# Turning attention probabilities with VectorE blocks and DMA instead of TensorE transposes

**Trace summary.** The page is one execution under the profiler, slowest core; times in us unless marked ns, Lnnn a source line. Parts: engine busy times, 40 slices in busy tenths (PEclk is TensorE's granted clock), DMA queues, the critical chain, the costliest instruction groups (busy, mean ns, idle before and its releaser), DMA issues.

```text
span 2198.3 us, 42496 instructions; the slowest of 8 cores (2185.3 to 2198.3 us)
## 1 busy us (share of the span) xinstructions
PE 2097.0 (95%) x14290; PEld 1361.7 (62%) x14290; DVE 1438.8 (65%) x2341; ACT 650.3 (30%) x1479; POOL 233.8 (11%) x120
## 2 busy tenths in 40 slices
PE   0799899999999999999999999999999999999999
PEld 0344475746685476854768567764868558675485
DVE  2697776757766567665676678675767567674455
ACT  4872140403231231402314033221404024130240
POOL 2006711002100100001000021001100011000100
PEclk9999999999999999999999999999999999999999
DMA  9999577864757536673366757576557825575134
GB/s 306 305 202 280 168 202 207 234 210 123 214 161 216 171 118 180 195 229 104 117 182 193 227 144 190 166 223 197 156 157 212 257 62 173 161 228 165 39 102 144
DMA packets 188287, 402.44 MB, mean 183 GB/s; under 512 B 17648, under 2 KB 122224, under 8 KB 169456
## 3 DMA queue, kind: packets, MB, share of 16 engines
q1 hardware_dynamic: 185344, 385.42, 58.4%
q0 software_dynamic: 1872, 12.06, 2.9%
q10 hardware_dynamic: 864, 2.24, 0.4%
HBM read 347.75 MB, written 60.29 MB: 186 GB/s over the span
## 4 chain that ended last, share of the span: by engine, by line
PE 86%; DMA 7%; DVE 3%; SPq 2%; issue 1%; ACT 1%; DVEq 0%; ACTq 0%
PE pA L924 23%; PE pA L1016 15%; PE pY L924 10%; PE pY L1016 9%; PE pA L1046 5%; PE pA L1064 5%; PE pA L1078 5%; PE pY L1094 3%; DMA big<-w2s 3%; PE pY L1128 3%; PE pA L1128 2%; PE pA L900 2%; DMA big<-w1t 2%; PE pA L974 1%; PE pA L883 1%
## 5 line engine op out<-in xcount | busy, mean ns | idle before, releaser
L1740 ACT ACTIVATE s<-pA,b_sb 128x256 f32<-128x256 f32 x720 | 302.3, 471 | 670.3 <-PE pA L924 665.3
L1016 PE MATMUL pA<-big,hb 128*128 128x512 fp8e4 x1568 | 350.5, 379 | 1.7 <-DMA big<-w2s 1.5
L1366 DVE TENSOR_TENSOR hb<-pY,s 128x512 bf16<-128x512 f32 x240 | 165.1, 688 | 156.5 <-ACT s L1740 61.6
L1016 PEld LDWEIGHTS pA<-big,hb 128*128 128x128 bf16 x1568 | 153.2, 98 | 175.2 <-issue 2.9
L924 PE MATMUL pA<-rg 128*128 128x256 f16 x1920 | 232.1, 273 | 3.2 <-DMA rg<-w1q 3.0
L924 PEld LDWEIGHTS pA<-rg 128*128 128x128 fp8e4 x1920 | 187.6, 98 | 32.0 <-issue 3.9
L924 PE MATMUL pA<-big,rg 128*128 128x256 f16 x1536 | 179.4, 273 | 1.2 <-DVE big L1267 1.2
L1860 POOL TENSOR_TENSOR big<-big,b2h 128x1024 f32<-128x1024 f32 x32 | 75.5, 2364 | 932.7 <-DVE xm L1213 922.2
L1684 ACT ACTIVATE lnv<-mv,eps_t 128x1 f32<-128x1 f32 x96 | 28.2, 294 | 468.0 <-DVE mv L1188 468.0
L924 PEld LDWEIGHTS pA<-big,rg 128*128 128x128 fp8e4 x1536 | 150.2, 98 | 20.2 <-issue 1.3
L924 PE MATMUL pA<-xa,rg 128*128 128x256 f16 x1344 | 157.2, 273 | 1.5 <-DMA xa<-lnx 1.5
(11 more groups left out here) (158 smaller groups left out, 2844.2 us busy)
## 6 DMA issues: line engine op xcount, KB each, us to landing
big<-w2s SPq DMA_DIRECT2D x64, 1024.0 KB, 7.2
rg<-w1b SPq DMA_DIRECT2D x360, 128.0 KB, 4.2
rg<-w1q SPq DMA_DIRECT2D x120, 384.0 KB, 4.9
big<-w2d SPq DMA_DIRECT2D x26, 1024.0 KB, 5.4
big<-w2d SPq DMA_DIRECT2D x26, 768.0 KB, 6.3
big<-w2t SPq DMA_DIRECT2D x16, 1024.0 KB, 11.8
rg<-w1q SPq DMA_DIRECT2D x120, 128.0 KB, 3.2
big<-w2s SPq DMA_DIRECT2D x30, 512.0 KB, 5.5
```

What stands on the lines that cost most here:

```text
L1016: m = e.matmul(ps[b][:], lhs[:, fc, :], W2S_(n % 3, fc), start=(fc == 0 and name in OPENS), stop=(fc == 15), skip_group_check=True)
L1366: e.tensor_tensor(h, ps[b][:].rearrange("p (s t) -> p s t", s=2), extra, ALU.add).then_inc(free[b], 1)
L1740: m = e.activation(dst[:, s], pA[b][:, s * 256:(s + 1) * 256], func, bias=b1_sb[:, fc:fc + 1])
```

**Old kernel.**

| | before |
|---|---|
| median of 3 runs | 2,200.32 us |
| the profiled execution, its time | 2,199.9 us |
| the profiled execution, its span | 2,198.3 us |
| spans of the 8 cores | 2,185.3 to 2,198.3 us |
| PE busy | 2,097.0 us, 95% |
| PE weight load (PEld) busy | 1,361.7 us, 62% |
| VectorE (DVE) busy | 1,438.8 us, 65% |
| ScalarE (ACT) busy | 650.3 us, 30% |
| GpSimd (POOL) busy | 233.8 us, 11% |
| PE's share of the chain that ended last | 86% |
| DMA's share of that chain | 7% |
| moved by DMA | 402.44 MB |
| granted TensorE clock, mean of each core | 0.996 to 0.998 |

**Reference program.**

```python
x = x + 0.5 * ffn(layernorm(x))
x = x + attn(layernorm(x))
x = x + 0.5 * ffn(layernorm(x))

def attn(x, w_q, w_k, w_v):          # x: (16, 2048, 1024)
    q, k, v = x @ w_q, x @ w_k, x @ w_v
    s = where(causal, q @ k.T / sqrt(1024), -inf)
    return softmax(s, axis=-1) @ v

def ffn(x, W1, b1, W2, b2):          # W1: (4096, 1024), ternary after quantizing
    return relu(x @ quantize(W1).T + b1) @ quantize(W2).T + b2
```

**Patch.** The transposes on TensorE, the copies out of PSUM and 24 filler matmuls ahead of the outputs of unit 4 are taken out. VectorE turns each tile's probabilities in blocks of 32x32 into `PB_` (step T), the sync queue stores them in device memory (also step T) and loads them back with the blocks exchanged (step U), into the place of `P_`. A block of weights for the output matmuls is then every `nj`-th element of a row.

```diff
 STEPS = (
-    QUERIES + "S1 S2 S3 B0 V1 V2 A2 B1 V3 V4 A3 B2 V5 T0 B3 V6 T1 V7 O0 R0 T2 O1 T3 O2 X0 O3",
...
-    QUERIES + "B0 A2 V1 B1 V2 S1 V3 A3 V4 B2 S2 V5 V6 B3 S3 T0 V7 T1 R0 O0 T2 O1 T3 O2 X0 O3",
+    QUERIES + "S1 S2 S3 T0 B0 V1 T1 V2 A2 T2 U0 B1 V3 T3 U1 V4 A3 B2 U2 V5 B3 U3 V6 V7 R0 O0 O1 O2 X0 O3",
...
+    QUERIES + "B0 A2 V1 T0 B1 V2 S1 U0 V3 A3 V4 B2 S2 T1 V5 V6 U1 B3 S3 T2 V7 T3 U2 R0 O0 U3 O1 O2 X0 O3",
 )
-LAST = ("Q0 Q1 Q2 Q3 Q4 Q5 Q6 Q7 V0 S0 V1 V2 S1 V3 V4 S2 V5 V6 S3 T0 V7 T1 "
-        "O0 A0 T2 B0 O1 A1 P0 T3 B1 O2 A2 P1 B2 O3 A3 B3 P2 P3 X0")
+LAST = ("Q0 Q1 Q2 Q3 Q4 Q5 Q6 Q7 V0 S0 V1 V2 S1 T0 V3 V4 U0 S2 T1 V5 V6 U1 S3 T2 V7 T3 U2 "
+        "O0 U3 A0 B0 O1 A1 P0 B1 O2 A2 P1 B2 O3 A3 B3 P2 P3 X0")
...
+    pt_d = nc.dram_tensor("pt_d", [UT, 128, 2048], BF16, kind="Internal").ap()
...
-    def PT_(i, lo, hi):
+    def PB_(i, lo, hi):
         return hb[:, 12288 + i % 2 * 2048 + lo:12288 + i % 2 * 2048 + hi]
+    def PT_(i, nj, j):
+        return P_(i, 0, nj * 128).rearrange("p (q t) -> p q t", t=nj)[:, :, j]
...
# sync queue
+            def turned_out(i):
+                w = (tiles + i) * 128
+                e.wait_ge(v_pt, c * UT + i + 1)
+                e.dma_start(out=pt_d[i, :, 0:w], in_=PB_(i, 0, w)).then_inc(dPW[i % 2], 16)
+            def turned_in(i):
+                w = (tiles + i) * 128
+                e.wait_ge(dPW[i % 2], 16 * (2 * c + i // 2 + 1))
+                src = pt_d[i, :, 0:w].rearrange("(a j) (q e) -> a j q e", a=4, q=4)
+                for q in range(4):
+                    e.dma_start(out=P_(i, 0, w)[32 * q:32 * q + 32, :].rearrange("j (a e) -> j a e", a=4),
+                                in_=src[:, :, q, :].rearrange("a j e -> j a e")).then_inc(dPR[i], 16)
...
# TensorE
-            def p_transposes(i):
-                nj = p * 4 + i + 1
-                for j0 in range(0, nj, 8):
-                    b, u = open_bank(R, freeT)
-                    for j in range(j0, min(j0 + 8, nj)):
-                        if j % 4 == 0:
-                            eb, eu = exp_at[i, j // 4]
-                            e.wait_ge(freeA[eb], eu)
-                        m = e.transpose(pTb[b][:, (j - j0) * 128:(j - j0 + 1) * 128],
-                                        P_(i, j * 128, (j + 1) * 128), id_sb[:])
-                    m.then_inc(fullT[b], 1)
-                    pt_at[i, j0 // 8] = (b, u)
...
-                if c == UPS and i == 0:
-                    keep_busy(ps[b0], 24)
+                e.wait_ge(dPR[i], 64 * (c + 1))
                 for j in range(nj):
-                    if j % 8 == 0:
-                        tb, tu = pt_at[i, j // 8]
-                        e.wait_ge(freeT[tb], tu)
                     for dh, b in ((0, b0), (1, b1)):
-                        m = e.matmul(ps[b][:], PT_(i, j * 128, (j + 1) * 128),
+                        m = e.matmul(ps[b][:], PT_(i, nj, j),
                                      V_(j, dh * 512, (dh + 1) * 512), start=(j == 0), stop=(j == nj - 1))
...
# VectorE
             def probabilities(i):
                 nj = p * 4 + i + 1
-                if i >= 2:
-                    for full, b, u in banks["O", i - 2]:
-                        e.wait_ge(full[b], u)
-                for j0 in range(0, nj, 8):
-                    b, u = R.take()
-                    w = min(8, nj - j0) * 128
-                    e.wait_ge(fullT[b], u)
-                    e.tensor_copy(PT_(i, j0 * 128, j0 * 128 + w), pTb[b][:, 0:w]).then_inc(freeT[b], 1)
+                b, u = banks[i, p]
+                e.wait_ge(freeA[b], u)
+                if c > 0 or i >= 2:
+                    e.wait_ge(dPW[i % 2], 16 * (2 * c + i // 2))
+                e.transpose(PB_(i, 0, nj * 128).rearrange("p (q i t) -> p q t i", q=4, i=32),
+                            P_(i, 0, nj * 128).rearrange("p (t q j) -> p q t j", q=4, j=32)).then_inc(v_pt, 1)
```

More of the change, by code:

```diff
@@ L67 @@
 STEPS = (
-    QUERIES + "S1 S2 S3 B0 V1 V2 A2 B1 V3 V4 A3 B2 V5 T0 B3 V6 T1 V7 O0 R0 T2 O1 T3 O2 X0 O3",
-    QUERIES + "S1 B0 A2 V1 B1 V2 S2 A3 V3 B2 S3 V4 V5 B3 V6 T0 V7 T1 O0 R0 T2 O1 T3 O2 X0 O3",
-    QUERIES + "B0 A2 V1 B1 S1 V2 A3 V3 B2 S2 V4 V5 B3 S3 V6 T0 V7 T1 R0 O0 T2 O1 T3 O2 X0 O3",
-    QUERIES + "B0 A2 V1 B1 V2 S1 V3 A3 V4 B2 S2 V5 V6 B3 S3 T0 V7 T1 R0 O0 T2 O1 T3 O2 X0 O3",
-)
-FIRST = ("Q0 Q1 Q2 Q3 Q4 A0 Q5 B0 Q6 A1 Q7 V0 S0 S1 S2 S3 B1 V1 V2 A2 B2 V3 V4 A3 B3 V5 T0 V6 T1 V7 "
-         "R0 O0 T2 O1 T3 O2 X0 O3")
-LAST = ("Q0 Q1 Q2 Q3 Q4 Q5 Q6 Q7 V0 S0 V1 V2 S1 V3 V4 S2 V5 V6 S3 T0 V7 T1 "
-        "O0 A0 T2 B0 O1 A1 P0 T3 B1 O2 A2 P1 B2 O3 A3 B3 P2 P3 X0")
+    QUERIES + "S1 S2 S3 T0 B0 V1 T1 V2 A2 T2 U0 B1 V3 T3 U1 V4 A3 B2 U2 V5 B3 U3 V6 V7 R0 O0 O1 O2 X0 O3",
+    QUERIES + "S1 B0 A2 V1 T0 B1 V2 S2 T1 A3 V3 U0 B2 S3 T2 V4 U1 V5 B3 T3 U2 V6 V7 U3 R0 O0 O1 O2 X0 O3",
+    QUERIES + "B0 A2 V1 T0 B1 S1 V2 U0 A3 V3 B2 S2 T1 V4 V5 U1 B3 S3 T2 V6 V7 T3 U2 R0 O0 U3 O1 O2 X0 O3",
+    QUERIES + "B0 A2 V1 T0 B1 V2 S1 U0 V3 A3 V4 B2 S2 T1 V5 V6 U1 B3 S3 T2 V7 T3 U2 R0 O0 U3 O1 O2 X0 O3",
+)
+FIRST = ("Q0 Q1 Q2 Q3 Q4 A0 Q5 B0 Q6 A1 Q7 V0 S0 S1 S2 S3 B1 V1 T0 V2 T1 A2 B2 U0 V3 T2 V4 T3 U1 A3 B3 V5 V6 U2 V7 "
+         "U3 R0 O0 O1 O2 X0 O3")
+LAST = ("Q0 Q1 Q2 Q3 Q4 Q5 Q6 Q7 V0 S0 V1 V2 S1 T0 V3 V4 U0 S2 T1 V5 V6 U1 S3 T2 V7 T3 U2 "
+        "O0 U3 A0 B0 O1 A1 P0 B1 O2 A2 P1 B2 O3 A3 B3 P2 P3 X0")
 FREED = [0, 1, 2, 3, 11] + list(range(4, 11))
@@ L479, in build_program @@
     v_ri = SEM("v_ri")
+    v_pt = SEM("v_pt")
+    dPW = [SEM(f"dPW{i}") for i in range(2)]
+    dPR = [SEM(f"dPR{i}") for i in range(UT)]
     def place(c):
@@ L715, in attention @@
             which, cc = next_norm(c)
+            tiles = place(c) * 4 + 1
+            def turned_out(i):
[9 more added lines that the diff above has]
+                                in_=src[:, :, q, :].rearrange("a j e -> j a e")).then_inc(dPR[i], 16)
             for kind, n in steps(c):
@@ L718, in attention @@
                     A.take()
+                elif kind == "T":
+                    turned_out(n)
+                elif kind == "U":
+                    turned_in(n)
                 elif kind == "V":
@@ L1055, in attention @@
             exp_at = {}
-            pt_at = {}
             def queries(co):
@@ L1144, in attention @@
                     values(n)
-                elif kind == "T":
-                    p_transposes(n)
                 elif kind == "O":
```

**Forecast.** TensorE was taken to bound the attention stages, so its removed work and waits, 19.7 us, come off the end, less 4 us given back. Likeliest 2,185 us against 2,200.3 us before, range 2,174 to 2,207; 0.68 for faster by over 0.2%.

**After the run.** The kernel now needs 3.6% more time.

The kernel became slower: 1.036 times the time before (95% interval 1.0341 to 1.0379). Faster by 0.7% had been forecast.

A forecast was written before the change was run, and what follows sets the result against it.

The forecast's parts named there:

- the price of VectorE's block turn: On VectorE: 1.24 us per 1,024 columns, so about 42 us for 34,816 columns, 18 us more than the copies' 23.9 us.
- VectorE is 65% busy and mostly not in the chain: In the attention stages: why the 18 us added to VectorE would cost little, within the 4 us given back.
- Latency of store and load: Between exponentials and output matmuls in a long unit: 2.1 us store, up to 8.0 us load; it just fits.
- give-back: 4 us set against the gain for latency waits, tight spots on VectorE and the sync queue waiting for stores.
- What TensorE is spared: In the attention stages: 272 transposes, 15.3 us, and 24 filler matmuls of the fifth unit, 1.3 us, come off the end.
- The forecast sum of 19.7 us: Gain on TensorE: transposes 15.3 us, filler matmuls 1.3 us, and 3.1 us of transposes waiting for VectorE.
- The rival named: Output matmuls' spaced weight loads, at three times 98 ns, no longer hide: 40 us, about 2,221 us; 0.21 for slower overall.

**Why the prediction was wrong.**

**The step that failed is the price of VectorE's block turn.** It was taken from the layer norm's turn, 1.24 us for 1,024 columns, and came to 42 us for all probabilities. That turn writes the 32 elements of a block side by side; the new one writes them as many elements apart as the tile has blocks of keys, 1 to 16, so up to 32 bytes. Spaced, 1,024 columns took 4.74 us, and all turns 146.1 us. With the write put side by side alone, the turns took 41.5 us and the kernel 1.0012 of the time before (0.9977 to 1.0047), in place of 1.036. So the main cause of the loss is the spaced write of the turn: 3.5% of the time, some 77 us. The trace behind the 1.24 us was of the same instruction but of another access pattern, and the destination in the diff said so.

The Trainium skill, Advanced Engine Details and Errata, section SBUF Cachelines, says that the SBUF has 16-byte lines and that accesses which go to another line each time are penalized. That the cost stops growing at 16 bytes apart agrees with it (4.6 ns a column at 8 elements, 4.5 ns at 16). But that accesses which stay in a line cost nothing does not fit: at 3 elements apart, 6 bytes, where a line takes two or three of the elements, a turn of 384 columns took 800 ns against 557 ns side by side.

**"VectorE is 65% busy and mostly not in the chain": true, and no shelter.** The forecast priced the added time on VectorE at nothing beyond a share of 4 us. But VectorE works through its steps one behind the other, and the turns stand between steps that others wait for. A turn of 7 to 9 us delays the next maxima, these the exponentials, and these TensorE's score banks: in the fourth unit a turn of 7.48 us left TensorE idle for 5.87 us, with VectorE busy only 69.83 of 100 us in that stage. That it is the time on the engine and not a disturbance by spaced writes was shown by repeating the side-by-side turn until turns took 153.6 us in place of 146.1 us: 1.045 of the time before (1.043 to 1.0471), with the same waits. Behind the waits of 3.35, 5.87 and 7.28 us of that stage TensorE's granted clock was 0.50 to 0.52 at first, so that the mean of the stage was 0.91, where it had been 1.00. Over the whole kernel the same 13,994 matmuls kept TensorE busy for 2,102.1 us with the slow turn and 2,086.2 us with the cheap one.

**Latency of store and load: durations near the forecast, give-back too small.** In the third, fourth, seventh and eighth unit stores took 2.1 to 3.7 us, most of them more than the 2.1 us of the forecast, and loads 2.1 to 6.3 us, under its 8.0 us. With a cheap turn TensorE waited 6.8 us for loads on the profiled core and up to 13.7 us on others, and leaving the trip out gave some 7 to 10 us (ratios 1.0012 and 0.9969), where 4 us had been set aside for all such waits. In the change as it stands TensorE waited 35.6 us for loads, but most of that is the turn ahead of them: it fell to 6.8 us with nothing of the trip changed. Part of it is the order of the sync queue, which stores tile 3 before it loads tile 2, so that tile 2's outputs also waited for tile 3's turn; how much that order cost by itself was not measured.

**What TensorE is spared: work right, worth too high.** The 272 transposes and 24 filler matmuls were put at 16.6 us, and with all turns made cheap and the trip left out, PE's busy time fell by 15.0 us. The time fell by only 0.3%, 7 us (0.9969, 0.9954 to 0.9985): TensorE idled 8.2 us longer, and its waits for ScalarE's value copies and VectorE's output sums had grown by 4.6 and 5.4 us. The earlier place of the turns may have a part in that: with the old order of steps the ratio was 0.9952 (0.9935 to 0.9969), which overlaps and leaves it open. The forecast sum of 19.7 us was thus not reached even with a turn of 1.2 ns a column and no trip: the two kernels gained some 7 and 11 us.

**The rival named was the wrong one.** The spaced weight loads were feared to take three times their 98 ns. They took 138 ns and stayed behind the matmul of 216 ns; with the weights read side by side and the slow turn kept, the kernel took 1.0351 (1.033 to 1.0373), as good as the change itself.

**What to carry to other kernels.**

Price an instruction by a row of the same operation with the same innermost step on both its source and its destination; here the step alone made a factor of 3.5. When work moves to an engine that has room on average, look at how long one piece of it is and which step of another engine, or of a queue, waits behind it: here 105 us more on an engine busy 65% of the time, in pieces of up to 9 us among steps of 1 to 2 us, cost 77 us. And work taken off the bounding engine need not come off the end in full: here 15.0 us less of it gave 7 us.

**What the runs showed of the hardware.**

- VectorE's 32x32 turn of 2-byte elements took 1.5, 1.3, 1.2 and 1.1 ns a column of 128 partitions for 384, 768, 1,024 and 2,048 columns written side by side, and 2.1, 3.6, 4.6 and 4.5 ns for the same widths written 3, 6, 8 and 16 elements apart.
- TensorE's weight load of 128 elements, 2 to 32 bytes apart, took 138 ns on average against 99 ns side by side, and with side-by-side loads the kernel was no faster beyond noise (1.0351 against 1.036).
- After 5.87 us of idleness TensorE issued at half rate at first (weight loads 0.42 us apart in place of about 0.2 us, granted clock 0.52 for 3.7 us, the level of 1.2 GHz), so that 32 matmuls took 8.38 us in place of 6.64 us.
- Stores of 288 to 512 KB from on-chip memory to device memory landed 2.1 to 3.7 us after issue, and the four loads of 72 to 128 KB each that brought them back 2.1 to 6.3 us after issue (medians of the four).
